# Turning the FFN operands by transposing DMAs instead of by TensorE

### What is the reference?

```python
x = x + layernorm(attn(layernorm(x), Wqkv, bqkv, Wo, bo))   # attention over the 8 batch elements, 16 heads
x = x + layernorm(ffn(layernorm(x), w1, b1, w2, b2))        # x: (8, 8192, 1024)

def act_quant(x):      # per row, to -128..127
    scale = 127.0 / clip(max(abs(x)), 1e-05)
    q = clip(round(x * scale), -128.0, 127.0) / scale
def weight_quant(w):   # whole matrix, to -1, 0, 1
    scale = 1.0 / clip(mean(abs(w)), 1e-05)
    q = clip(round(w * scale), -1.0, 1.0) / scale
def bitlinear(x, w, b):
    return act_quant(rmsnorm(x)) @ weight_quant(w).T + b
def ffn(x, w1, b1, w2, b2):                                 # w1: (4096, 1024), w2: (1024, 4096)
    return bitlinear(gelu(bitlinear(x, w1, b1)), w2, b2)
```

### What was edited?

The transposes of uq and gq on TensorE are gone, with pG and the identity in f16. ACT now subtracts MAGIC in place, from f16 to bf16 in the same bytes: gq in four pieces behind the Gelus of chunks 0 to 3, uq behind the Gelu of chunk 5. SP then issues one transposing DMA for each, SBUF to SBUF: gq (1 MB) to gT, uq (256 KB) to uT. TensorE waits for them (gL, uL), and DVE waits for them before it writes gq or uq again. The PSUM that pG leaves goes to pH, 4 buffers in place of 3. SP's output stores and its loads of ol and xb are reordered around the two DMAs.

```diff
@@ -149,26 +147,22 @@
             pO = pa.enter_context(nc.psum_tensor("pO", [128, 2, 512], F32))
         with ExitStack() as pb:
             pY = pb.enter_context(nc.psum_tensor("pY", [128, E], F32))
-            pH = pb.enter_context(nc.psum_tensor("pH", [128, 3, 512], F32))
-            pG = pb.enter_context(nc.psum_tensor("pG", [128, 8, 128], F16))
+            pH = pb.enter_context(nc.psum_tensor("pH", [128, 4, 512], F32))
             pF = pb.enter_context(nc.psum_tensor("pF", [128, E], F32))
 
...
-        def fills_to(it):
-            return 4 * min(max(it - 1, 0), nt) + min(max(it + 1, 0), nt)
 
         def w_src(q):
             if q < 32:
...
@@ -242,15 +235,32 @@
             load_o(1)
             load_xb(1)
             load_o(2)
+
+            def turn_g(q):
+                sp.wait_ge(SM["gC"], 4 * q + 4)
+                if q >= 2:
+                    sp.wait_ge(SM["fR"], q - 1)
+                sp.dma_start_transpose(out=gT[q % 2][:], in_=gq[:].bitcast(BF16)).then_inc(SM["gL"], 16)
+
+            def turn_u(y):
+                sp.wait_ge(SM["uC"], y + 1)
+                if y >= 2:
+                    sp.wait_ge(SM["hR"], 8 * (y - 1))
+                sp.dma_start_transpose(out=uT[y % 2][:], in_=uq[:].bitcast(BF16)).then_inc(SM["uL"], 16)
+
             for it in range(-1, nt + 3):
-                if it + 2 < nt and it >= 0:
-                    load_xb(it + 2)
+                a, q, y = it - 3, it - 1, it + 1
                 if it + 3 < nt and it >= 0:
                     load_o(it + 3)
-                a = it - 3
+                if 0 <= q < nt:
+                    turn_g(q)
                 if 0 <= a < nt:
                     sp.wait_ge(SM["oR"], a + 1)
                     sp.dma_start(out=rows(dout, a), in_=fb[a % 2][:]).then_inc(SM["oSt%d" % (a % 2)], 16)
+                if it + 2 < nt and it >= 0:
+                    load_xb(it + 2)
+                if y < nt:
+                    turn_u(y)
             sp.wait_ge(SM["oSt0"], 8 * nt)
             sp.wait_ge(SM["oSt1"], 8 * nt)
 
...
@@ -400,7 +410,7 @@
                                        vh[T % 4][:, g, :], pT[:, g, :], start=True, stop=True)
                 ins.then_inc(SM["avR"], 1)
 
-            t.wait_ge(SM["idL"], 32)
+            t.wait_ge(SM["idL"], 16)
             for T in range(4):
                 turn(T)
             for s in range(nt + LAG_O):
...
@@ -428,28 +438,8 @@
             t.wait_ge(SM["vE"], 8 * nst)
             t.wait_ge(SM["oE"], nt)
             t.wait_ge(SM["woL"], 16)
-            fill = [0]
-
-            def turn_u(y):
-                t.wait_ge(SM["uR"], y + 1)
-                if fill[0]:
-                    t.wait_ge(SM["gXE"], fill[0])
-                for k in range(8):
-                    ins = t.transpose(pG[:, k, :], uq[:, 128 * k:128 * k + 128], idh[:])
-                ins.then_inc(SM["gX"], 1)
-                fill[0] += 1
-
-            def turn_g(q, part):
-                t.wait_ge(SM["gR"], q + 1)
-                t.wait_ge(SM["gXE"], fill[0])
-                for k in range(8):
-                    k0 = 1024 * part + 128 * k
-                    ins = t.transpose(pG[:, k, :], gq[:, k0:k0 + 128], idh[:])
-                ins.then_inc(SM["gX"], 1)
-                fill[0] += 1
-
             for it in range(-1, nt + 3):
-                y, b, c, q = it + 1, it, it - 2, it - 1
+                y, b, c = it + 1, it, it - 2
                 if y < nt:
                     t.wait_ge(SM["oL%d" % (y % 3)], 16 * (y // 3 + 1))
                     if y >= 1:
...
@@ -464,20 +454,20 @@
                 for ch in range(8):
                     if 0 <= b < nt:
                         if ch == 0:
-                            t.wait_ge(SM["gXE"], fills_to(it))
+                            t.wait_ge(SM["uL"], 16 * b + 16)
                             if b == 0:
                                 t.wait_ge(SM["w1L"], 16)
                         n = 8 * b + ch
-                        if n >= 3:
-                            t.wait_ge(SM["hE"], n - 2)
+                        if n >= 4:
+                            t.wait_ge(SM["hE"], n - 3)
                         for et in range(8):
-                            ins = t.matmul(pH[:, n % 3, :], uT[b % 2][:, et, :],
+                            ins = t.matmul(pH[:, n % 4, :], uT[b % 2][:, et, :],
                                            w1[:, et, 512 * ch:512 * ch + 512],
                                            start=(et == 0), stop=(et == 7))
                         ins.then_inc(SM["hR"], 1)
                     if 0 <= c < nt:
                         if ch == 0:
-                            t.wait_ge(SM["gXE"], fills_to(it))
+                            t.wait_ge(SM["gL"], 16 * c + 16)
                             if c == 0:
                                 t.wait_ge(SM["w2L"], 16)
                             if c >= 1:
...
@@ -489,10 +479,6 @@
                                                start=(kt == 0), stop=(kt == 31))
                         if ch == 7:
                             ins.then_inc(SM["fR"], 1)
-                    if 0 <= q < nt and 3 <= ch < 7:
-                        turn_g(q, ch - 3)
-                if y < nt:
-                    turn_u(y)
 
         def scalar_prog(s):
             own = Own(s, SM["sO"])
...
@@ -593,22 +579,15 @@
 
             s.wait_ge(SM["avR"], nt)
             s.wait_ge(SM["oF"], 16 * nst)
-            fill = [0]
-
-            def evac_u(y):
-                s.wait_ge(SM["gX"], fill[0] + 1)
-                if y >= 2:
-                    s.wait_ge(SM["hR"], 8 * (y - 1))
-                s.activation(uT[y % 2][:], pG[:], ACT.Identity, bias=mmag[:, 0:1]).then_inc(SM["gXE"], 1)
-                fill[0] += 1
-
-            def evac_g(q, part):
-                s.wait_ge(SM["gX"], fill[0] + 1)
-                if q >= 2:
-                    s.wait_ge(SM["fR"], q - 1)
-                s.activation(gT[q % 2][:, 8 * part:8 * part + 8, :], pG[:], ACT.Identity,
-                             bias=mmag[:, 0:1]).then_inc(SM["gXE"], 1)
-                fill[0] += 1
+            def centre_u(y):
+                s.wait_ge(SM["uR"], y + 1)
+                s.activation(uq[:].bitcast(BF16), uq[:], ACT.Identity, bias=mmag[:, 0:1]).then_inc(SM["uC"], 1)
+
+            def centre_g(q, part):
+                if part == 0:
+                    s.wait_ge(SM["gR"], q + 1)
+                piece = gq[:, 1024 * part:1024 * part + 1024]
+                s.activation(piece.bitcast(BF16), piece, ACT.Identity, bias=mmag[:, 0:1]).then_inc(SM["gC"], 1)
 
             for it in range(-1, nt + 3):
                 b, y, q = it, it + 1, it - 1
...
@@ -623,12 +602,12 @@
                         s.wait_ge(SM["hE"], 8 * b + c + 1)
                         s.activation(hb[:, 512 * c:512 * c + 512], hb[:, 512 * c:512 * c + 512],
                                      ACT.Gelu).then_inc(SM["gE"], 1)
-                    if 0 <= q < nt and 3 <= c < 7:
-                        evac_g(q, c - 3)
+                    if 0 <= q < nt and c < 4:
+                        centre_g(q, c)
                     if c == 3 and y < nt:
                         abs_z()
-                if y < nt:
-                    evac_u(y)
+                    if c == 5 and y < nt:
+                        centre_u(y)
                 if 0 <= b < nt:
                     s.wait_ge(SM["gE"], 8 * b + 8)
                     s.activation(gsq[:], hb[:], ACT.Square, accum_out=ssg[b % 2][:]).then_inc(SM["sQ"], 1)
...
@@ -809,7 +788,7 @@
                 own.done(v.tensor_scalar(ccb[:], ccb[:], MAGIC, None, ALU.add))
                 own.wait()
                 if y >= 1:
-                    v.wait_ge(SM["gX"], fills_to(y - 1))
+                    v.wait_ge(SM["uL"], 16 * y)
                 v.tensor_scalar(uq[:], zb[y % 5][:], cca[:, 0:1], ccb[:, 0:1],
                                 ALU.mult, ALU.add).then_inc(SM["uR"], 1)
 
...
@@ -818,7 +797,7 @@
                 v.wait_ge(SM["hR"], n + 1)
                 if c == 0 and b >= 1:
                     v.wait_ge(SM["gR"], b)
-                v.scalar_tensor_tensor(hb[:, 512 * c:512 * c + 512], pH[:, n % 3, :], k1[b % 2][:, 0:1],
+                v.scalar_tensor_tensor(hb[:, 512 * c:512 * c + 512], pH[:, n % 4, :], k1[b % 2][:, 0:1],
                                        b1b[:, 512 * c:512 * c + 512], ALU.mult, ALU.add).then_inc(SM["hE"], 1)
 
             def g_max(b, c):
...
@@ -839,7 +818,7 @@
                 own.done(v.scalar_tensor_tensor(gca[:], rg[b % 2][:], 127.0, grc[:], ALU.mult, ALU.mult))
                 own.wait()
                 if b >= 1:
-                    v.wait_ge(SM["gX"], fills_to(b + 1) - (1 if b + 1 < nt else 0))
+                    v.wait_ge(SM["gL"], 16 * b)
                 v.tensor_scalar(gq[:], hb[:], gca[:, 0:1], MAGIC, ALU.mult, ALU.add).then_inc(SM["gR"], 1)
 
             for it in range(-1, nt + 3):
```

(9 more changed lines are left out.)

### Where does the old version spend its time?

One profiled execution on the slowest core, in us unless ns is written; L12 is line 12 of the kernel. 1 busy time (PEld: TensorE's weight loads), 2 busy tenths in 40 slices (PEclk: granted clock), 3 DMA queues, 4 the chain that ended last, 5 costly groups with the idle time before them and its releaser, 6 DMA issues.

```text
span 3143.1 us, 58614 instructions; the slowest of 8 cores (3129.8 to 3143.1 us)
## 1 busy us (share of the span) xinstructions
PE 2946.3 (94%) x20482; PEld 1434.5 (46%) x20482; DVE 2379.2 (76%) x4042; ACT 1633.8 (52%) x1922; POOL 415.2 (13%) x1096
## 2 busy tenths in 40 slices
PE   4899999999716999999999999999999999999997
PEld 2444444444303444444444444444444444444443
DVE  2688888888626777877877877877777777778774
ACT  2788799999603344444444444444444444444442
POOL 3111111111001111111111111111111111111110
PEclk9999999999858999999999999999999999999999
DMA  9888777776661111111111111111111111111100
GB/s 150 207 231 230 197 199 201 195 201 178 171 172 38 30 48 35 37 48 35 40 46 34 42 43 34 43 42 34 44 42 34 45 41 34 46 40 34 45 17 28
DMA packets 283810, 268.16 MB, mean 85 GB/s; under 512 B 216064, under 2 KB 230400, under 8 KB 281088
## 3 DMA queue, kind: packets, MB, share of 16 engines
q1 hardware_dynamic: 230704, 140.08, 16.2%
q10 hardware_dynamic: 27936, 83.90, 9.1%
q0 software_dynamic: 24880, 40.42, 6.3%
HBM read 197.21 MB, written 75.50 MB: 87 GB/s over the span
## 4 chain that ended last, share of the span: by engine, by line
PE 85%; DVE 7%; DMA 4%; issue 2%; ACT 1%; POOL 0%; SPq 0%; DVEq 0%; ACTq 0%; POOLq 0%
PE pF L487 25%; PE pH L474 24%; PE pj L360 14%; PE pY L459 7%; PE pj L371 7%; PE pG L447 4%; DMA xs<-x 2%; DMA vh<-vscr 1%; PE pO L399 1%; PE pS L387 1%; PE pG L438 1%; DVE gq L843 1%; PE pX L339 1%; DVE hb L821 1%; DVE yb L764 1%
## 5 line engine op out<-in xcount | busy, mean ns | idle before, releaser
L474 PE MATMUL pH<-w,uT 128*128 128x512 fp8e4 x4096 | 967.6, 379 | 5.7 <-DVE hb L821 4.2
L487 PE MATMUL pF<-w,gT 128*128 128x512 fp8e4 x4096 | 966.0, 379 | 3.6 <-DVE fb L752 3.6
L624 ACT ACTIVATE hb<-hb 128x512 f32<-128x512 f32 x512 | 321.6, 628 | 1094.0 <-DVE hb L821 1094.0
L487 PEld LDWEIGHTS pF<-w,gT 128*128 128x128 bf16 x4096 | 400.4, 98 | 486.4 <-issue 4.5
L474 PEld LDWEIGHTS pH<-w,uT 128*128 128x128 bf16 x4096 | 390.2, 98 | 430.6 <-issue 7.9
L821 DVE SCALAR_TENSOR_TENSOR hb<-pH,two,b1b 128x512 f32<-128x512 f32 x512 | 380.5, 744 | 263.6 <-PE pH L474 256.7
L360 PE MATMUL pj<-tT,wq 128*128 128x512 bf16 x2048 | 481.1, 384 | 10.6 <-DVE vn L670 7.8
L826 DVE TENSOR_REDUCE gm<-hb 128x1 f32<-128x512 f32 x512 | 346.5, 677 | 16.9 <-ACT hb L624 16.9
L609 ACT ACTIVATE gT<-pG,mmag 128x1024 bf16<-128x1024 f16 x256 | 282.3, 1103 | 56.8 <-PE pG L447 56.8
L360 PEld LDWEIGHTS pj<-tT,wq 128*128 128x128 bf16 x2048 | 189.7, 99 | 223.9 <-issue 21.5
L459 PE MATMUL pY<-wo,ol 128*128 128x512 bf16 x1024 | 237.5, 386 | 22.4 <-DMA ol<-oscr 22.4
(11 more groups left out here) (97 smaller groups left out, 2866.9 us busy)
## 6 DMA issues: line engine op xcount, KB each, us to landing
wst<-w1T ACTq DMA_DIRECT2D x64, 512.0 KB, 7.3
wst<-w2T ACTq DMA_DIRECT2D x64, 512.0 KB, 6.6
xb<-x SPq DMA_DIRECT2D x64, 512.0 KB
out<-fb SPq DMA_DIRECT2D x64, 512.0 KB
xs<-x POOLq DMA_DIRECT2D x120, 256.0 KB, 7.7
vscr<-vn SPq DMA_DIRECT2D x128, 128.0 KB, 7.1
vh<-vscr SPq DMA_DIRECT2D x128, 128.0 KB, 7.4
oscr<-oT SPq DMA_DIRECT2D x16, 1024.0 KB
```

Source lines behind the costliest of these rows:

```text
L474: ins = t.matmul(pH[:, n % 3, :], uT[b % 2][:, et, :], w1[:, et, 512 * ch:512 * ch + 512], start=(et == 0), stop=(et == 7))
L487: ins = t.matmul(pF[:, 512 * half:512 * half + 512], gT[c % 2][:, kt, :], w2[:, kt, 512 * half:512 * half + 512], start=(kt == 0), stop=(k ...
L624: s.activation(hb[:, 512 * c:512 * c + 512], hb[:, 512 * c:512 * c + 512], ACT.Gelu).then_inc(SM["gE"], 1)
```

### How fast was the old version?

| | before |
|---|---|
| time, median of 3 runs | 3141.63 us (3137.53 to 3143.25) |
| span of the profiled execution, slowest core | 3143.1 us |
| PE busy | 2946.3 us (94%) |
| DVE busy | 2379.2 us (76%) |
| ACT busy | 1633.8 us (52%) |
| POOL busy | 415.2 us (13%) |
| matmuls pH (L474), pF (L487) | 967.6 us, 966.0 us |
| matmuls pY (L459) | 237.5 us |
| transposes of gq (L447) | x2048, 156.4 us |
| ACT pG to gT (L609) | x256, 282.3 us |
| q1, the hardware DMA queue with the most packets | 16.2% of 16 engines |

### Did it help?

The edit cost 11.1% of the run time.

The kernel became slower: 3491.71 us (median of 5 runs, 3491.14 to 3631.34) against 3141.98 us, ratio 1.1114 with a 95% interval of 1.1095 to 1.1133. Some executions had the cores of one die at a lower clock; they are left out of every ratio here. The profiled execution spans 3490.2 us, against 3143.1 us before.

The account below looks back on a forecast made before the run. The prediction took TensorE to bound the FFN stage: 3142 us, minus 154 of transposes, plus 8 for the first and last tiles, about 2995 us. Range 2970 to 3190; faster 0.68, same 0.04, slower 0.28.

Parts of the forecast that it names:

- What bounds the kernel, and what the change takes off TensorE: FFN stage: TensorE sets the time, 398.63 of 400 us busy; its 40 transposes cost 2.4 us a tile, about 154 us.
- The separate allowance of 8 us for the first and last tiles: First and last tiles: some 8 us added, because nothing there covers a transposing DMA.
- gT: Transposing DMA of gq, 1 MB: 15 us until wanted, 7 to 15 us estimated to land, so it probably fits.
- uT: Transposing DMA of uq, 256 KB, behind gT's megabyte: some 5 us until wanted, just about fits.
- a microsecond or two of waiting a tile: TensorE's possible wait on uT in each tile; each microsecond costs 64 us.
- The way to the other side: Transposing DMA far below a plain copy, gT 20 us and more, gq loop over 33.5 us; slower overall 0.28.
- slower case: Loop of quantizing, centring, turning and freeing gq exceeds the tile by 2 us: about 3270 us; slower overall 0.28.
- The case's own sum, 3270 us: Time if gT takes 20 us and the gq loop exceeds the tile's 33.5 us by 2 us: about 3270 us.

Follow-up runs that it names:

- the two together: Changed kernel with uq's transposing DMA issued ahead of the load and the store, and each of these split into four DMAs of 32 rows: 2984.47 us, ratio 0.9482.

### Why was the prediction wrong?

**What bounds the kernel, and what the change takes off TensorE: right.** The forecast said that TensorE alone sets the FFN stage and that its transposes cost 2.4 us a tile, 154 us in all. With the full change and only SP's order of issue altered, the kernel took 2993 us against the forecast 2995, with TensorE 400.00 of 400 us busy; its profiled span was 153.8 us shorter than that of the kernel before (2989.3 against 3143.1). The separate allowance of 8 us for the first and last tiles was hardly needed. With gq alone turned by DMA the kernel took 3019 us, four fifths of the gain.

**gT: right.** The forecast gave it 15 us of slack and 7 to 15 us of DMA. It landed in 6.7 us, and TensorE waited for it once, 4.0 us.

**uT: the step that failed.** The forecast set 5 us of slack against a small DMA "in the same queue behind gT's megabyte", and allowed a microsecond or two of waiting a tile. The slack was right: uq's DMA was issued at 2021.87 in the tile looked at, and TensorE ran out of other work at 2027.4. The landing and its neighbour were wrong. gT's transfer was over by about 2018, before uq was even rounded (2019.68). Ahead of uT stood the output store and the load of xb, which the change issues between the two transposing DMAs. The landing was 11.1 us in the median where some 5 were to be had, and in place of one or two microseconds each tile paid some 6 us of waiting (390.7 us in 63 waits) and 2 us of lowered clock.

**The main cause of the 350 us:** uT's DMA waited in SP's queue behind a store and a load of 512 KB each, both confined to about 4 of the 16 DMA engines (mostly four packets at a time, 15 us for the two). It cost some 500 us, the 350 of the loss and the 150 that the change gains without it. Issuing uT's DMA ahead of them brought the kernel from 3492 to 2993 us and uT's landing from 11.1 to 3.0 us. Leaving the order alone and splitting the two transfers so that they use all engines brought it to 2996 us and 3.6 us. The trace of the kernel before shows the confinement already, in windows behind the issue of its store (2000.54) and load (2003.06):

```profile
2002.00:2006.00 4.00, 4.00 (x26) 2.10 (x25) 3.79 (x7) 0.71 (x2) 0.86 (x3) 1.00 0.23 51
2008.00:2016.00 8.00, 7.97 (x49) 3.94 (x48) 4.75 (x12) 4.61 (x6) 0.00 (x0) 1.00 0.24 91
```

The trace of the kernel before even has a price for a transfer behind these two. This is the row of its DMA issues (the last number is the median us to landing) for the 256 KB load that followed them:

```profile
ol<-oscr SPq DMA_DIRECT2D x64, 256.0 KB, 13.4
```

Nobody needed ol soon, so it was harmless there; with the two split ol landed in 3.5 us. The forecast priced one transfer by another of its size (512 KB in 7.3 us, from another queue) and looked at what stood ahead of uT only as far as gT's megabyte.

By the Trainium skill, page "DMA: Bandwidth & Descriptors", section "Rules for kernel authors", a copy whose outermost dimension c is under 16 runs on at most c engines. The trace agrees: the rows of this store and load are addressed in DRAM as 4 groups of 32, and the share is 0.24, with mostly four packets under way. The same page, section "Queues, rings and completion order", says that each engine consumes the descriptors of one queue in order. The trace agrees with that too: the last packet of the store and the load ends at 2032.4, and uT completes only behind it.

**Why a landing of 11 us in place of 3 cost some 500 us.** The wait closes a loop: uT lands, TensorE makes the chunks of pH, DVE rounds uq of the next tile inside them, ACT centres it, SP issues, uT lands. In one tile uT came at 1994.63, uq was rounded by 2020.49, the DMA was issued at 2021.87 and TensorE went on at 2034.16: 39.5 us round, and while the kernel keeps this order, with uq rounded behind the sixth chunk of pH, other work cannot hide what exceeds TensorE's own 31.1 us. Rounding uq earlier was not tried. The waits also cost twice, through the clock. These windows of the changed kernel follow one wait, with PE's busy time after the width of the window (PEclk is the third number from the end):

```profile
2027.00:2030.00 3.00, 0.44 (x3) 0.00 (x0) 2.44 (x5) 0.65 (x2) 1.51 (x4) 1.00 0.43 97
2030.00:2031.00 1.00, 0.00 (x0) 0.00 (x0) 0.72 (x3) 0.00 (x0) 0.07 (x1) 1.00 0.13 53
...
2032.00:2034.00 2.00, 0.00 (x0) 0.00 (x0) 1.96 (x1) 0.00 (x0) 0.00 (x0) 0.50 0.83 174
2034.00:2037.00 3.00, 2.84 (x7) 1.05 (x8) 0.39 (x1) 0.00 (x0) 0.00 (x0) 0.50 0.11 17
...
2038.00:2039.00 1.00, 1.00 (x4) 0.35 (x3) 1.00 (x3) 0.25 (x1) 0.00 (x0) 0.60 0.00 0
2039.00:2040.00 1.00, 1.00 (x6) 0.49 (x5) 0.98 (x1) 1.00 (x2) 0.00 (x0) 1.00 0.00 0
```

TensorE fell idle at about 2027.4, its granted clock was at the lower of its two levels (0.50, 1.2 GHz) from 2032, and it came back to 1.00 (2.4 GHz) only by 2039, after nearly five microseconds of work at half speed. Over the kernel, the matmuls of pH and pF were busy for 1068.5 and 1002.0 us, against 969.5 and 969.8 us with uT's DMA issued first: 131 us of lost clock. The sum closes: 2993 us, plus 390.7 - 25.1 = 366 us of waits, plus 131 us of clock, is 3490 us; measured 3491.71.

**The way to the other side: wrong mechanism.** The forecast's slower case had the transposing DMA run far below a plain copy, 20 us for gT, and a loop through the buffer gq that would then be longer than a tile. gT's DMA ran at 217 GB/s, and it was the plain copies behind it in the queue that were slow. The kernel was slower, as that case said, but not for its reason. The case's own sum, 3270 us, does not come out either. In the run with uT's DMA issued first, DVE began to round gq at 1983.23 and SP issued its DMA at 1996.93; 20 us of landing on top would make a loop of 33.7 us, which is 2.6 us over the 31.1 us of the new tile but level with the 33.5 us of the old one: about 3160 us, as an estimate. The range ended at 3190 us, three microseconds of waiting a tile above 2995 and below the forecast's own slower case; 6.0 us of waiting and 2 us of clock a tile lay beyond it.

What stays open: whether the store or the load did more of the harm, which was not tried one at a time; whether rounding uq earlier would have made room for the slow landing, and the last 9 to 12 us between each single edit and the two together, which the intervals hardly separate.

### What carries over to other kernels?

Before a small, urgent DMA goes into a queue, list what is issued ahead of it on that queue and how many DMA engines each of those uses: a DMA share near 0.25 that lasts can be a transfer on a quarter of the engines, and whoever stands behind it waits all the same. Issue what a busy engine waits for first, and what nobody waits for last; or cut slow transfers so that their outermost dimension spreads them over all engines. Moving work from the bottleneck engine to a DMA gains about the work moved (149 us of the 154 here) as long as the landing stays inside its slack, and past that a wait on TensorE costs its length and some lowered clock behind it.

### What was not expected of the hardware?

A transposing DMA, SBUF to SBUF in 256-byte packets, moved 1 MB at about 217 GB/s with all DMA engines and landed in 6.7 us, 256 KB in 3.0 us. It held SP for 4.8 us and 1.23 us in issuing. By the Trainium skill, page "DMA: Bandwidth & Descriptors", section "Latency and other measured facts", a transposing DMA reached 261 GB/s in one kernel, where the middle dimension was not contiguous, and some 350 to 400 GB/s is to be had in the contiguous case. The 217 GB/s here are below both, and they are what counts for this shape. Behind a transfer that used few engines SP itself was held longer: 6.3 us in the median for the same 256 KB, up to 10.3 us, against 1.23 us when uT's DMA went first or the two were split, so such a queue also delays whatever the issuing engine does next: in the tile above SP was held from 2021.87 to 2028.89.
